# Attention: averages of two units in one step, four probability buffers, and the divide ahead of the next weighing

## The chip, the cores and the metric

The kernel runs on one core of a Trainium2 chip. The metric is the device time of one execution in microseconds (us), as the median of several runs. All times here are in us unless ns is written.

## What is computed

The kernel is a whole small network of four blocks over 16 sequences of 256 tokens with 128 channels: a block of cosines and a small feed-forward part, a routed feed-forward block, an attention block, and the routed block again. The change touches the attention block alone, whose core is:

```python
q, k, val = (proj(Wq), proj(Wk), proj(Wv))          # 16 heads of 8
R_hat = (1.0 + jnp.exp(vv)) / (1.0 + jnp.exp(vv - wv * R))
scores = jax.nn.relu(jnp.einsum('bhqd,bhkd->bhqk', q, k)) * R_hat[None]
scores = jnp.where(causal[None, None], -jnp.inf, scores)
attn = jax.nn.softmax(scores / np.sqrt(hd).astype(x.dtype), axis=-1)
ctx = jnp.einsum('bhqk,bhkd->bhqd', attn, val)
```

So for every sequence and head, 256 x 256 scores go through relu, a weighting by distance with the causal mask, a softmax, and a product with the values.

## The kernel before

The attention stage is the function `attend`. One sequence (here called a batch) is cut into six units. The first two are narrow: queries 0 to 127 against keys 0 to 127, eight heads each. The other four are wide: queries 128 to 255 against all 256 keys, four heads each. Every unit thus has 128 x 1024 scores. The 16 batches make 96 units. The list `UNITS` has the 12 units of two batches, u is a unit's place in it and g its number among the 96. The units of one batch and one query tile make a group: `ends` marks the last unit of a group (u = 1, 5, 7, 11) and `begins` the first (0, 2, 6, 8). All of these last units are odd and all first ones even.

A unit passes through these operations:

- `scores` (TensorE, L1073 for narrow units, L1081 and L1086 for wide ones) writes to one of two score banks, and waits until the unit two before it was weighed, which frees the bank.
- `relu` (ScalarE, L1210) for wide units only.
- `weigh` (VectorE) multiplies by the table and finds the maximum of each row: L1150 and L1155 for a narrow unit, L1159 (a small memset that begins it) and L1163 for a wide one. It writes to one of four buffers `weighted` and waits until the unit four before it was turned.
- `shift` (GpSimd, L1195) subtracts the maxima.
- `turn` (TensorE, L1096): eight transposes into two banks `turned_bank`, each free once `exp` of the unit before has read it.
- `exp` (ScalarE, L1217, two instructions) writes the probabilities to one of two buffers `probs`. It waits until the unit two before it was averaged.
- `average` (TensorE, L1116): sixteen matmuls in the trace (eight in the code) with 9 columns of weights each (8 values and a one for the sum). Four heads write to four strips of 32 partitions of `ctxT_bank`. The other operations of TensorE use the whole width.
- At the end of a group: `keep_ctxT` (ScalarE, L1227) copies `ctxT_bank` to SBUF, `turn_back` (TensorE, L1131) turns it with four transposes into `ctx_bank`, and `divide` (VectorE, L1175 reciprocal and L1177 product) divides by the sums. `turn_back` waits for `ctx_done`, the divide of the group before it, since there is one `ctx_bank`.

The order on each engine is written out by `in_steps`: at step s an engine runs its operations one after the other, each for the unit s minus its lag. TensorE has scores (lag 0), turn (4), average (5), turn_back (6). ScalarE has relu (0), exp (4), keep_ctxT (5). VectorE has weigh (0), divide (7), in this order within a step. GpSimd has shift (0). The engines wait for each other through semaphores that count finished units (`scored`, `weighted_done`, `shifted`, `turned`, `exped`, `averaged`) or finished groups (`ctxT_sbuf`, `turned_back`, `ctx_done`).

SP loads the inputs. Queries and keys of a batch (`load_stack`, L806 and L808, three DMAs each of 192 KB) go to one of two buffers, and values (L818) too. Those of a batch are loaded once the scores of the batch two before it are done (`scored` at a multiple of six), and values once that batch is averaged (`averaged` at a multiple of six). The narrow scores at the start of a batch (u = 0 and 6) wait for the queries and keys.

In the prediction, S4 and S5 are the scores of the third and fourth wide unit of a batch (fifth and last step).

Of the kernel before, what the change touches and what calls it, by code (L numbers as in the profile page):

```python
# [13 lines left out]
P = 128  # L14
# [964 lines left out]
def attend(nc, const, v_ones, table, q_dram, k_dram, places, ctx_out):  # L979
# [9 lines left out]
    UNIT = 8 * P  # L989
# [4 lines left out]
    with ExitStack() as stack:  # L994
        def sb(name, shape, dt=FP32):
            return stack.enter_context(nc.sbuf_tensor("t_" + name, shape, dt))

        def bank(name, n=1):
            return stack.enter_context(nc.psum_tensor("t_" + name, [P, 512 * n], FP32))

        def sem(name):
            return stack.enter_context(nc.semaphore("t_" + name))
# [5 lines left out]
        gate = sb("gate", [P, W])  # L1008
        near_table = sb("near_table", [P, NH, P])
        ctxT = [sb(f"ctxT{p}", [P, NH // PER * P]) for p in range(2)]  # L1010
        probs = [sb(f"probs{p}", [P, UNIT]) for p in range(2)]
        recs = [sb(f"rec{p}", [P, NH]) for p in range(2)]
        score_banks = [bank(f"score{p}", 2) for p in range(2)]
        turned_bank = [bank(f"turned{p}") for p in range(2)]
        ctxT_bank, ctx_bank = bank("ctxT_bank"), bank("ctx_bank")
        scored, relu_done, weighted_done, topped, shifted, turned, exped, averaged = (sem(n) for n in (
            "scored", "relu_done", "weighted_done", "topped", "shifted", "turned", "exped", "averaged"))
# [4 lines left out]
        def in_steps(eng, stages):  # L1022

            lags = max(lag for _, lag in stages)
            for s in range(NU):
                for f, lag in stages:
                    if s >= lag:
                        f(s - lag, s - lag, 0)  # L1030
            with eng.Fori(1, BATCH // 2) as i:
                for s in range(NU):
                    for f, lag in stages:
                        f(i * NU + (s - lag), (s - lag) % NU, i if s >= lag else i - 1)
            for s in range(TOTAL, TOTAL + lags):
                for f, lag in stages:
                    if s - lag < TOTAL:
                        f(s - lag, (s - lag) % NU, BATCH // 2 - 1)

        def first(g, n):  # L1040

            return isinstance(g, int) and g < n


        group = [2 * b + tile for b, tile, _, _ in UNITS]
        ends = [u + 1 == NU or group[u + 1] != group[u] for u in range(NU)]
        wide_before = [sum(tile for _, tile, _, _ in UNITS[:u]) for u in range(NU)]
# [13 lines left out]
        @block.tensor  # L1061
        def _(pe):
            def scores(g, u, pair):
                b, tile, head, heads = UNITS[u]
                keys = (tile + 1) * P
                out = score_banks[u % 2]
                if u % (NU // 2) == 0:
                    pe.wait_ge(stacked[b], (pair + 1) * STACK_LOADS)
                if not first(g, 2):
                    pe.wait_ge(weighted_done, g - 1)  # L1070
                if tile == 0:
                    for k in range(heads):
                        last = nc.tensor.matmul(out[:, k * P:(k + 1) * P], qs[b][:, head + k, 0:P], ks[b][:, head + k, 0:P],  # L1073
                                                start=True, stop=True, skip_group_check=True)
                    last.then_inc(scored, 1)
                    return
                for half in range(2):
                    per = heads // 2
                    own = out[:, half * 512:(half + 1) * 512].rearrange("p (h k) -> p h k", h=per)

                    nc.tensor.matmul(own[:, :, keys - P:keys], const["ident16"][:, :],  # L1081
                                     const["after"][:, :].unsqueeze(1).broadcast_to((P, per, P)),
                                     start=True, stop=False, skip_group_check=True)
                    for k in range(per):
                        h = head + half * per + k
                        last = nc.tensor.matmul(own[:, k, :], qs[b][:, h, tile * P:(tile + 1) * P],  # L1086
                                                ks[b][:, h, 0:keys], start=False, stop=True, skip_group_check=True)
                last.then_inc(scored, 1)

            def turn(g, u, pair):  # L1090
                pe.wait_ge(shifted, g + 1)
                for half in range(2):
                    if not first(g, 1):
                        pe.wait_ge(exped, g * 2 + (half - 1))
                    for j in range(4):
                        last = nc.tensor.transpose(turned_bank[half][:, j * P:(j + 1) * P],  # L1096
                                                   weighted[u % W][:, (half * 4 + j) * P:(half * 4 + j + 1) * P],
                                                   const["ident"][:, :])
                    last.then_inc(turned, 1)

            def average(g, u, pair):
                b, tile, head, heads = UNITS[u]
                blocks = tile + 1
                if u % (NU // 2) == 0:
                    pe.wait_ge(values_here[b], (pair + 1) * 16)
                if first(g, 1):
                    pe.wait_ge(bank_blank, 1)
                elif begins[u]:
                    pe.wait_ge(ctxT_sbuf, pair * 4 + group[u])
                pe.wait_ge(exped, g * 2 + 2)  # L1110
                for quad in range(heads // PER):
                    for j in range(blocks):
                        for k in range(PER):
                            h = head + quad * PER + k
                            n = (quad * PER + k) * blocks + j
                            last = nc.tensor.matmul(  # L1116
                                ctxT_bank[k * GAP:k * GAP + HD + 1, h // PER * P:(h // PER + 1) * P],
                                values[b][:, (j * NH + h) * (HD + 1):(j * NH + h + 1) * (HD + 1)],
                                probs[u % 2][:, n * P:(n + 1) * P], start=(j == 0), stop=(j == blocks - 1),
                                skip_group_check=True)  # L1120
                last.then_inc(averaged, 1)

            def turn_back(g, u, pair):
                if not ends[u]:
                    return
                done = pair * 4 + group[u]
                pe.wait_ge(ctxT_sbuf, done + 1)
                if not first(done, 1):
                    pe.wait_ge(ctx_done, done)
                for n in range(NH // PER):  # L1130
                    last = nc.tensor.transpose(ctx_bank[:, n * P:(n + 1) * P], ctxT[group[u] % 2][:, n * P:(n + 1) * P],  # L1131
                                               const["ident"][:, :])
                last.then_inc(turned_back, 1)

            in_steps(nc.tensor, ((scores, 0), (turn, 4), (average, 5), (turn_back, 6)))

        @block.vector
        def _(dve):
# [42 lines left out]

            nc.vector.memset(ctxT_bank[:, :], 0.0).then_inc(bank_blank, 1)
            dve.wait_ge(near_made, 1)
            in_steps(nc.vector, ((weigh, 0), (divide, 7)))

        @block.gpsimd
        def _(pool):
# [16 lines left out]
        @block.scalar  # L1204
        def _(act):
            def relu(g, u, pair):
                if UNITS[u][1] == 0:
                    return
                act.wait_ge(scored, g + 1)
                nc.scalar.activation(score_banks[u % 2][:, :], score_banks[u % 2][:, :], ACT.Relu).then_inc(relu_done, 1)  # L1210

            def exp(g, u, pair):
                if not first(g, 2):
                    act.wait_ge(averaged, g - 1)
                for half in range(2):
                    act.wait_ge(turned, g * 2 + (half + 1))
                    nc.scalar.activation(probs[u % 2][:, half * 512:(half + 1) * 512], turned_bank[half][:, :],  # L1217
                                         ACT.Exp).then_inc(exped, 1)

            def keep_ctxT(g, u, pair):  # L1220
                if not ends[u]:
                    return
                done = pair * 4 + group[u]
                act.wait_ge(averaged, g + 1)
                if not first(done, 2):
                    act.wait_ge(turned_back, done - 1)
                nc.scalar.copy(ctxT[group[u] % 2][:, :], ctxT_bank[:, :]).then_inc(ctxT_sbuf, 1)  # L1227

            in_steps(nc.scalar, ((relu, 0), (exp, 4), (keep_ctxT, 5)))
# [286 lines left out]
```

## Time and profile before

| | us |
|---|---|
| median of 3 runs | 837.19 (835.32 to 838.6) |
| profiled execution | 837.17 |
| its span on the core | 835.1 |
| attention stage in the span, about | 397 to 640 |

The times in a row are from the start of the span. "x8" is a number of instructions merged into one row, which then has the time from the first start to the last end. Behind it, in brackets, stands how long the engine was idle before, and what ended that. PE is TensorE's matmuls, PEld its weight loads, DVE is VectorE, ACT ScalarE, POOL GpSimd, SPq the queue of the sync engine. Matmuls are pipelined, so the next one starts before the one before has ended: the distance between starts tells what an operation costs TensorE.

### The profile page before, as it was taken

Reading aid. Unit: us, or ns where it says so; the run is one execution under the profiler, and the core shown is the slowest. Engines: PE = TensorE matmul, PEld = TensorE weight load, DVE = VectorE, ACT = ScalarE, POOL = GpSimd, SP = SyncE. Lnnn points to the kernel's source line nnn. Section 1 sums busy time; section 2 is a strip of 40 time slices with the busy share of each in tenths; the row PEclk is TensorE's granted clock in tenths of the full one; section 3 lists DMA queues with packets and bytes.
Section 4 is the critical chain, followed back from the end, with each engine's and each line's share of the span. In section 5 each row is a group of like instructions: output and inputs, shape, how many; then the busy total and the mean of one; then the engine's idle time right before and its main releaser. Section 6 shows DMA issues by size and latency. Waiting matters only on the chain. (4 is left out here: it accounts for less than half of the span.)

```text
span 835.1 us, 17197 instructions
## 1 busy us (share of the span) xinstructions
PE 560.9 (67%) x5170; PEld 457.0 (55%) x5171; DVE 480.7 (58%) x1659; ACT 394.0 (47%) x755; POOL 499.8 (60%) x497
## 2 busy tenths in 40 slices
PE   0098899710029995662799999999997820099980
PEld 0055557510029994331577777777776820099980
DVE  2378888359614441881777878788784950034422
ACT  1467776541014442353477777878775200034430
POOL 3556786217836664463777787878775617546660
PEclk9986767755559998796699999999999855589995
DMA  9970000001112221476123233232300001122216
GB/s 204 177 215 1 0 2 1 0 0 41 44 36 67 64 69 53 112 204 191 33 91 98 86 91 94 88 95 86 102 32 1 1 7 54 41 62 66 66 50 204
DMA packets 65650, 61.16 MB, mean 73 GB/s; under 512 B 6496, under 2 KB 58976, under 8 KB 63312
## 3 DMA queue, kind: packets, MB, share of 16 engines
q1 hardware_dynamic: 52624, 47.21, 22.4%
q0 software_dynamic: 4544, 9.35, 3.3%
q10 hardware_dynamic: 8448, 4.20, 1.8%
q8 instruction: 16, 0.26, 0.1%
q14 instruction: 18, 0.15, 0.1%
HBM read 35.49 MB, written 22.88 MB: 70 GB/s over the span
## 5 line engine op out<-in xcount | busy, mean ns | idle before, releaser
L1195 POOL TENSOR_TENSOR t_weighted<-t_weighted,t_top 128x1024 f32<-128x1024 f32 x96 | 181.1, 1894 | 51.8 <-DVE t_top L1155 36.3
L1217 ACT ACTIVATE t_probs<-t_turned 128x512 f32<-128x512 f32 x192 | 104.3, 601 | 17.9 <-PE t_turned L1096 17.9
L682 DVE COPY e_up_w<-w 128x512 f32 x78 | 33.4, 428 | 124.6 <-PE e_hid_bank L716 58.0
L653 POOL DMA_INDIRECT expert_out<-e_yt,e_number x78 | 84.2, 1079 | 34.6 <-issue 34.6
L1096 PE MATMUL t_turned<-ident,t_weighted 128*128 128x128 f32 x768 | 100.9, 274 | 0.5 <-ACT t_probs L1217 0.5
L708 PE MATMUL e_xT_bank<-ident,e_xt 128*128 128x128 f32 x78 | 22.9, 296 | 114.6 <-DMA e_xt<-slots 114.2
L533 POOL DMA_INDIRECT slots<-routed,slot x64 | 67.3, 1051 | 46.6 <-DVE slot L487 27.7
L1163 DVE CUSTOM_DVE_ANT_0 t_weighted<-t_score,table 128x256 f32<-128x256 f32 x256 | 93.3, 421 | 2.9 <-PE t_turned L1096 2.9
L1210 ACT ACTIVATE t_score<-t_score 128x1024 f32<-128x1024 f32 x64 | 65.3, 1020 | 54.1 <-PE t_score L1086 54.1
L716 PE MATMUL e_hid_bank<-e_xT,e_up_w 128*128 128x128 f32 x624 | 87.1, 285 | 0.3 <-DVE e_xT L671 0.3
L1096 PEld LDWEIGHTS t_turned<-ident,t_weighted 128*128 128x128 f32 x768 | 86.1, 141 | 2.2 <-POOL t_weighted L1195 0.8
L726 PE MATMUL e_y_bank<-w,e_hidT 128*128 x624 | 82.8, 276 | 0.0
L716 PEld LDWEIGHTS e_hid_bank<-e_xT,e_up_w 128*128 128x128 f32 x624 | 79.1, 199 | 1.8 <-issue 0.9
L634 ACT ACTIVATE e_hidT<-e_hid_bank 128x512 f32<-128x512 f32 x78 | 46.6, 597 | 64.7 <-PE e_hid_bank L716 64.7
L726 PEld LDWEIGHTS e_y_bank<-w,e_hidT 128*128 128x128 f32 x624 | 76.6, 193 | 0.1
L708 PEld LDWEIGHTS e_xT_bank<-ident,e_xt 128*128 128x128 f32 x78 | 11.4, 147 | 118.4 <-DMA e_xt<-slots 115.6
L1116 PE MATMUL t_ctxT_bank<-t_probs,values 128*9 128x128 f32 x1536 | 60.0, 274 | 0.2 <-ACT t_probs L1217 0.2
L634 ACT ACT_TABLE_LOAD x2 | 2.6, 1283 | 109.1 <-PEq L401 109.1
L363 PEld LDWEIGHTS a_ffn_bank<-w2T,a_hT 128*128 128x128 f32 x256 | 46.5, 282 | 12.0 <-issue 10.5
L354 PE MATMUL a_h_bank<-a_qT,w1T 16*128 16x512 f32 x64 | 48.4, 904 | 3.7 <-ACT a_qT L307 2.0
L363 PE MATMUL a_ffn_bank<-w2T,a_hT 128*128 128x128 f32 x256 | 49.1, 373 | 0.0
L1086 PE MATMUL t_score<-ks,qs 72*128 72x256 bf16 x256 | 47.6, 280 | 0.0
(198 smaller groups left out, 1106.7 us busy)
## 6 DMA issues: line engine op xcount, KB each, us to landing
qs<-query_parts SPq DMA_DIRECT2D x48, 192.0 KB
ks<-key_parts SPq DMA_DIRECT2D x48, 192.0 KB
slots<-blank SPq DMA_DIRECT2D x2, 2515.5 KB, 27.0
e_xt<-slots SPq DMA_DIRECT2D x78, 64.5 KB, 1.8
query_parts<-p_split_q SPq DMA_DIRECT2D x16, 192.0 KB, 2.7
key_parts<-p_split_k SPq DMA_DIRECT2D x16, 192.0 KB, 3.8
values<-v_ones SPq DMA_DIRECT2D x16, 144.0 KB, 2.1
x<-in_L_attn_a_x ACTq DMA_DIRECT2D x8, 256.0 KB, 8.5
```

Of the source, the lines that this page charges most:

```text
L363: last = nc.tensor.matmul(ffn_bank[c % 2][:, k * C:(k + 1) * C], hT[:, f, k * P:(k + 1) * P], const["w2T"][:, f, :], start=(f == 0 and k = ...
L533: nc.gpsimd.indirect_dma_start(out=slots_dram[:, :], out_offset=bass.IndirectOffsetOnAxis(ap=const["slot"][:, t:t + 1], axis=0), in_=route ...
L634: nc.scalar.activation(hidT[:, u % 2, :], hid_bank[u % 2][:, :], ACT.Gelu_apprx_tanh).then_inc(hid_sbuf, 1)
L653: nc.gpsimd.indirect_dma_start(out=y_dram[:, :], out_offset=bass.IndirectOffsetOnAxis(ap=number[:, u:u + 1], axis=0), in_=yt[:, u, :], in_ ...
L716: last = nc.tensor.matmul(hid_bank[u % 2][:, k * P:(k + 1) * P], up_w[u % 2][:, k * P:(k + 1) * P], xT[:, u % 2, :], start=True, stop=True)
L726: last = nc.tensor.matmul(y_bank[u % 2][:, 0:C], hidT[:, u % 2, k * P:(k + 1) * P], w["w2"][:, bass.ds(e * (NHC * C) + k * C, C)], start=( ...
L1096: last = nc.tensor.transpose(turned_bank[half][:, j * P:(j + 1) * P], weighted[u % W][:, (half * 4 + j) * P:(half * 4 + j + 1) * P], const ...
L1116: last = nc.tensor.matmul(ctxT_bank[k * GAP:k * GAP + HD + 1, h // PER * P:(h // PER + 1) * P], values[b][:, (j * NH + h) * (HD + 1):(j * ...
L1163: last = nc.vector.tensor_tensor_reduce(out=weighted[u % W][:, own], in0=score_banks[u % 2][:, own], in1=table[:, head + k, SEQ - keys:SEQ ...
L1195: nc.gpsimd.tensor_tensor(view, view, tops[u % W][:, 0:heads].unsqueeze(2).broadcast_to((P, heads, (tile + 1) * P)), ALU.subtract).then_in ...
L1210: nc.scalar.activation(score_banks[u % 2][:, :], score_banks[u % 2][:, :], ACT.Relu).then_inc(relu_done, 1)
L1217: nc.scalar.activation(probs[u % 2][:, half * 512:(half + 1) * 512], turned_bank[half][:, :], ACT.Exp).then_inc(exped, 1)
```

## The change

`probs` gets four buffers in place of two, and `exp` waits until the unit four before was averaged. At an even unit's step TensorE averages nothing; at an odd unit's step (u odd, which is step u + 5) it averages the even unit before it and then this one. `average_of` is the old `average`, unchanged but for the buffer number. On VectorE `divide` stands ahead of `weigh` in each step, with its lag of 7 as before.

```diff
-        probs = [sb(f"probs{p}", [P, UNIT]) for p in range(2)]
+        probs = [sb(f"probs{p}", [P, UNIT]) for p in range(4)]
...
-            def average(g, u, pair):
+            def average_of(g, u, pair):
...
-                                probs[u % 2][:, n * P:(n + 1) * P], start=(j == 0), stop=(j == blocks - 1),
+                                probs[u % 4][:, n * P:(n + 1) * P], start=(j == 0), stop=(j == blocks - 1),
                                 skip_group_check=True)
                 last.then_inc(averaged, 1)
+
+            def average(g, u, pair):
+
+                if u % 2 == 1:
+                    average_of(g - 1, u - 1, pair)
+                    average_of(g, u, pair)
...
-            in_steps(nc.vector, ((weigh, 0), (divide, 7)))
+            in_steps(nc.vector, ((divide, 7), (weigh, 0)))
...
             def exp(g, u, pair):
-                if not first(g, 2):
-                    act.wait_ge(averaged, g - 1)
+                if not first(g, 4):
+                    act.wait_ge(averaged, g - 3)
                 for half in range(2):
                     act.wait_ge(turned, g * 2 + (half + 1))
-                    nc.scalar.activation(probs[u % 2][:, half * 512:(half + 1) * 512], turned_bank[half][:, :],
+                    nc.scalar.activation(probs[u % 4][:, half * 512:(half + 1) * 512], turned_bank[half][:, :],
                                          ACT.Exp).then_inc(exped, 1)
```

## Rows read from the trace of the kernel before

**Rows 1.** The page: the span of the profiled execution.

```profile
span 835.1 us, 17197 instructions
```

**Rows 2.** Busy time in 20 us: length, PE, PEld, DVE, ACT, POOL, clock, DMA.

```profile
521.00:541.00 20.00, 19.27 (x267) 15.62 (x263) 16.34 (x71) 16.26 (x28) 16.69 (x9) 1.00 0.28 85
```

**Rows 3.** Timeline of TensorE, first scores of batches 3, 11 and 16.

```profile
426.60 0.62 PE L1073 MATMUL t_score<-ks,qs 72*128 72x128 bf16 x8 [0.64 <-DMA ks<-key_parts]
...
542.62 0.61 PE L1073 MATMUL t_score<-ks,qs 72*128 72x128 bf16 x8
...
614.95 0.61 PE L1073 MATMUL t_score<-ks,qs 72*128 72x128 bf16 x8
```

**Rows 4.** Timeline of TensorE, 523 to 534 us: start, duration, operation.

```profile
523.24 0.28 PE L1081 MATMUL t_score<-after,ident 128*128 128x256 bf16 x1
...
523.92 1.04 PE L1096 MATMUL t_turned<-ident,t_weighted 128*128 128x128 f32 x8
524.88 0.62 PE L1116 MATMUL t_ctxT_bank<-t_probs,values 128*9 128x128 f32 x16
525.44 0.28 PE L1081 MATMUL t_score<-after,ident 128*128 128x256 bf16 x1
...
528.13 0.61 PE L1073 MATMUL t_score<-ks,qs 72*128 72x128 bf16 x8
...
530.11 0.62 PE L1073 MATMUL t_score<-ks,qs 72*128 72x128 bf16 x8
...
532.89 0.63 PE L1131 MATMUL t_ctx_bank<-ident,t_ctxT 128*128 128x128 f32 x4 [0.73 <-DVE t L1177]
533.36 0.27 PE L1081 MATMUL t_score<-after,ident 128*128 128x256 bf16 x1
```

**Rows 5.** Waits from 370 to 640 us: total, times, longest.

```profile
PEld t_ctxT_bank L1116 <- issue: 15.9, 95, 0.2
...
PE t_ctx_bank L1131 <- DVE t L1177: 9.6, 14, 0.7
...
PE t_score L1073 <- DMA ks<-key_parts: 0.6, 1, 0.6
```

**Rows 6.** Instructions by line, 370 to 640 us: busy, mean ns, idle before.

```profile
L1116 PE MATMUL t_ctxT_bank<-t_probs,values 128*9 128x128 f32 x1536 | 60.0, 274 | 0.2 <-ACT t_probs L1217 0.2
```

**Rows 7.** Timeline of VectorE, 527 to 537 us.

```profile
527.69 0.06 DVE L1159 MEMSET t_gate<- 128x1 f32 x1 [0.89 <-ACT t_score L1210]
...
529.66 1.23 DVE L1150 SCALAR_TENSOR_TENSOR t_weighted<-t_score,t_near_table 128x1024 f32<-128x1024 f32 x1 [0.47 <-PE t_turned L1096]
...
532.05 0.25 DVE L1175 RECIPROCAL t_rec<-t_ctx_bank 128x16 f32<-128x16 f32 x1
...
532.68 1.23 DVE L1150 SCALAR_TENSOR_TENSOR t_weighted<-t_score,t_near_table 128x1024 f32<-128x1024 f32 x1
...
535.40 0.06 DVE L1159 MEMSET t_gate<- 128x1 f32 x1 [0.24 <-ACT t_score L1210]
...
536.82 0.25 DVE L1175 RECIPROCAL t_rec<-t_ctx_bank 128x16 f32<-128x16 f32 x1
```

**Rows 8.** Timeline of ScalarE, the relus of the third and fourth wide unit.

```profile
524.12 1.01 ACT L1210 ACTIVATE t_score<-t_score 128x1024 f32<-128x1024 f32 x1 [0.20 <-PE t_score L1086]
...
526.46 1.06 ACT L1210 ACTIVATE t_score<-t_score 128x1024 f32<-128x1024 f32 x1
```

**Rows 9.** Timeline in batch 1: a wide weighing begins; scores that waited for it.

```profile
404.45 0.06 DVE L1159 MEMSET t_gate<- 128x1 f32 x1
...
405.95 0.40 PE L1081 MATMUL t_score<-after,ident 128*128 128x256 bf16 x1 [1.18 <-DVE t_top L1163]
```

**Rows 10.** Timeline of SP's queue: the first load DMA for batches 3 and 11.

```profile
410.20 0.80 SPq L806 DMA_DIRECT2D qs<-query_parts  x1
...
526.82 0.77 SPq L806 DMA_DIRECT2D qs<-query_parts  x1
```

**Rows 11.** Busy time in 0.5 us, the columns of rows 2; last is GB/s.

```profile
540.50:541.00 0.50, 0.50 (x7) 0.50 (x5) 0.50 (x5) 0.50 (x3) 0.50 (x1) 1.00 0.09 33
```

## The prediction

> **What bounds the kernel now.** I read the page first (how long the span is [rows 1]), then the busy times of a stretch of the attention stage, then the chain in that stretch engine by engine. The edit touches nothing outside the attention stage. There TensorE works 19.27 of 20 us at its higher clock, 2.4 GHz (granted 1.00), while VectorE, ScalarE and GpSimd work 15.6 to 16.7 of 20 [rows 2]. So the reader should see one full engine and three that are about 80% full, each of which can take over once TensorE gets shorter.
>
> The stage repeats every batch of six units (two narrow, then four wide). From the narrow scores of batch 3 at 426.60 to those of batch 16 at 614.95 are 13 batches [rows 3], 14.49 us each. I write one batch out from TensorE's order [rows 4]. Wide scores to turn: 523.92 - 523.24 = 0.68. Turn to average: 0.96. Average to the next scores: 0.56. A turn back: 533.36 - 532.89 = 0.47; rounded up to 0.48. A narrow step of scores, turn and average takes 530.11 - 528.13 = 1.98, so narrow scores cost 0.46. Sum: 2 x 0.46 + 4 x 0.68 + 6 x 0.96 + 6 x 0.56 + 2 x 0.48 = 13.72. The rest is the wait of the second turn back for VectorE's divide, 0.73 in this batch [rows 4], 9.6 us in 14 batches [rows 5]: 14.45, which agrees.
>
> **Part 1, two averages in one step.** The distances of starts give what a switch between the averages' strips and full-width matmuls costs. Sixteen average matmuls of 0.274 each occupy 0.62 [rows 4, 6], so their starts are (0.62 - 0.27) / 15 = 0.023 apart and sixteen take 0.37; yet 0.56 passes before the next scores start. Eight turns last 1.04, so starts are 0.11 apart and eight take 0.88; yet 0.96 passes before the average. So going into an average and out of it costs 0.08 + 0.19 = 0.27, and the weight loads show the same as idle time ahead of each average that nothing released: 95 times, 15.9 us [rows 5]. Two averages back to back have one such pair of gaps instead of two. The second costs 0.37 if the gap vanishes and 0.56 + 0.08 = 0.64 if it stays; I take 0.37, since within an average matmuls of different heads already follow each other at that spacing. Three pairs save 3 x 0.27 = 0.81: TensorE's own sum becomes 12.91.
>
> The number of matmuls, weight loads and semaphore increments is the same. The even unit is averaged one step later; its probabilities now have two more buffers, and exp's wait for `averaged` asks for a unit that was averaged at least two steps earlier, so ScalarE waits for it no more than now: nothing. All groups end on odd units, so the copy of ctxT and the turn back keep their steps. SP's waits on `averaged` ask for multiples of six, which odd units complete: nothing moves there but with the step itself.
>
> **Part 2, the divide first.** Its duration stays: from the reciprocal to the next weighing 532.68 - 532.05 = 0.63 [rows 7]. Its place moves ahead of the weighing of its step. The turn back of the next group then finds it long done, and the 0.73 goes. But the same 0.63 now stands twice in front of a weighing: before the first narrow one and before the first wide one. What is queued behind it on VectorE is that weighing, and behind that GpSimd's shift and TensorE's scores two steps later.
>
> **What is late next: VectorE's loop.** TensorE alone would give 12.91, but scores of the third wide unit (S4) need the score bank that the first wide unit's weighing frees. Let x be the start of S4. S5 then starts at x + 0.68 + 0.96 + 0.93 = x + 2.57 (the pair of averages lies in this step; now it is x + 2.20). Relu starts 0.88 after scores (524.12 - 523.24) [rows 8]: x + 3.45; ScalarE is free by x + 3.22, where the relu started in this batch, so here it is the scores that hold it. The weighing starts 1.23 after the relu (527.69 - 526.46) [rows 7, 8]: x + 4.68. It frees VectorE after 1.42 (536.82 - 535.40): x + 6.10. Divide: x + 6.73. Two narrow weighings at 2.39 each (529.66 to 532.05): x + 11.51. Divide: x + 12.14. From the beginning of a wide weighing to scores that wait for its end, 405.95 - 404.45 = 1.50 [rows 9]: the next S4 at x + 13.64. So VectorE's loop gives 13.64 a batch, and TensorE stands idle for most of the difference to 12.91.
>
> **And the loads of q and k.** They are issued once a batch, 526.82 being 1.38 after S5 [rows 4, 10], and needed by the narrow scores two batches on. Their traffic is at its end about 541.0 [rows 11], 15.6 after S5; the narrow scores at 542.62, 17.2 after S5, start without a wait for them [rows 3]. So they land between 15.6 and 17.2 after S5. Batch 3 did wait 0.64 for them [rows 3]. In the new order the narrow scores would be ready at S5 + 0.68 + 0.88 + 0.48 = S5 + 2.04 in the next batch. If they wait d for the load, landing = 2.04 + P + d, where P is the batch. Narrow weighing needs its buffer turned, 529.66 - 528.13 = 1.53 after the scores, so it starts at x + 4.61 + d + 1.53; that passes the x + 6.73 above once d is over 0.59, and then P = 13.05 + d. With the middle of the bounds, 16.4: d = 0.65, P = 13.70. With 15.6, P is 13.64; with 17.2, P = 14.10. I take 13.70, since no row is nearer to one end than to the other.
>
> The load's rows leave 1.6 us open between last traffic and first use. The Trainium skill ("DMA: Bandwidth & Descriptors", the section Anatomy of one DMA) fits a fixed cost of about 2.0 us to a DMA, on another issuing path than SP's, and puts most of it down to the receipt after the last byte. By that rule the load would land near the upper end, and the sum would be 5.6 us of gain instead of 10.8, as in (b) below; the trace agrees only in part, because not all of 2 us fits before 542.62.
>
> **The sum.** 14.49 - 13.70 = 0.79 over the 13 batches: 10.3 us. Batches 1 and 2 give nothing, since batch 3 waits for the first load, issued at 410.20 before any average. Behind batch 16, S5 and its weighing come about 0.9 sooner, and the last pair of averages runs one behind the other, 0.4 later: 0.5 (bounds 0 and 1). In all 10.8. The profiled execution took 837.17, 2 us over its span [rows 1], and the median of the three runs is 837.19, the same: 826.4 us.
>
> **Rivals.** (a) Both loops are looser than I think and TensorE is the bound. Loads that land at 15.6 still hold P: P + d = 13.52 and P = 12.91 + d give P = 13.2, 17.3 us of gain, 820. For it: TensorE is the full engine now. Against: the first wide weighing started at 535.40 now, only 0.24 after VectorE had come free, so there is hardly slack to take. (b) The loads land late, at 17.2: P = 14.10, 5.6 us, 831.6. (c) The change does not do what it says: the gap belongs to each unit's average (its wait for `exped`), not to the change between kinds. Then TensorE's sum stays 13.72, VectorE's loop is 13.91, and with loads P + d = 14.36 and P = 13.72 + d give 14.04: 6.4 us, 830.8. (d) Slower: loads of successive batches collide. The first one took 16.3 from issue at 410.20 until its scores could go at 426.5 [rows 3, 10]; with the 1.38, 17.7 after S5. At P = 13.70 a load begins while up to 2.1 us of the one before is still under way (it lasts up to 15.8). If that is added in full, landing is 19.8 after S5, 2P = 19.8 - 2.04 + 13.05, P = 15.4: 13 x 0.92 = 12 us slower, 849. It decides from a landing 18.0 after S5 (2P = 2 x 14.49). Against: one wait of 0.6 for k is all that the waits show [rows 5].
>
> **How the numbers follow.** Forecast 0.58, (a) 0.12, (b) 0.14, (c) 0.08, (d) 0.05, and 0.03 for something else that gives about no change. Over or under 0.5% (4.2 us, about what a measurement can tell from no change) lie 833.0 and 841.4. The forecast, (a), (b) and (c) are faster, though (b) and (c) are within 2 us of the bound, so 0.05 of them goes to the same: faster 0.87, same 0.09, slower 0.04. The range runs from (a) to (b), and a little past each, since the three runs of before lie within 1.9 us of their median: 819.5 to 832.5.
>
> **What would show it.** Right: the idle time of average weight loads falls from 95 times to about 48; the wait of turn back for the divide is gone; narrow scores start 13.5 to 13.9 apart per batch; TensorE's rows show in its place short waits of wide scores (S4) for VectorE's weighing and of narrow scores for the loads, together about 0.8 a batch. Shift, exp and relu keep their durations. Wrong: scores 13.2 apart or less (TensorE bound); a gap between the two averages of a pair (c); narrow scores that wait over 1 us for k at each batch, (b) or (d).

## The result, and the profile after

The changed kernel took 829.73 us (median of 12 runs, 825.91 to 833.88), the kernel before in the same set 837.71 (12 runs). The ratio is 0.9916 (95%: 0.9893 to 0.9940), or 7.0 us less; one run of the kernel before took 977.39 and is left out of it. The forecast was 826.4, 10.8 less. The direction and the range held, and the forecast gain was half as large again as the measured one.

The profiled execution took 828.15, with this span (page, its first line):

```profile
span 826.0 us, 17223 instructions
```

That is 9.1 under [rows 1]. From the first scores of the attention stage to the first transposes of the next stage are 241.88 before and 235.13 after, so 6.75 of the 9.1 lie where the edit is. The other 2.3 lie outside it, where nothing was edited. That part of the span varies: it is 590.9 in this execution of the changed kernel and 593.1 in the one profiled as its control below, and 588.5 to 597.1 in the eight profiled executions with these query loads. So the stage and its batch say more than one span.

The waits in the stage, 395 to 640 us (engine, operation and line, what it waited for: us in total, times, longest):

```profile
PE t_score L1073 <- PEq L826: 15.1, 1, 15.1
PEld t_ctxT_bank L1116 <- issue: 8.0, 48, 0.2
PEld t_score L1081 <- DVE t_top L1169: 7.0, 16, 1.7
PE t_score L1073 <- DMA ks<-key_parts: 7.0, 12, 0.9
PE t_score L1081 <- DVE t_top L1169: 2.6, 5, 1.2
```

Against [rows 5]: the weight loads of averages stand idle 48 times instead of 95, and the wait of turn back for the divide is gone from the list. In its place narrow scores wait for keys in 12 batches of 14 instead of one, and wide scores wait for VectorE's weighing. The busy times of the same 20 us as [rows 2], in the same columns, show the same: TensorE now stands idle for 1.02, nearly all of it in two waits for keys, where it stood 0.73 in one wait for the divide.

```profile
521.00:541.00 20.00, 18.98 (x273) 16.22 (x272) 16.68 (x58) 15.57 (x26) 15.49 (x9) 1.00 0.41 106
```

The narrow scores of batches 3 and 16, from the timeline of TensorE, beside [rows 3]:

```profile
424.16 0.62 PE L1073 MATMUL t_score<-ks,qs 72*128 72x128 bf16 x8 [0.58 <-DMA ks<-key_parts]
...
605.96 0.61 PE L1073 MATMUL t_score<-ks,qs 72*128 72x128 bf16 x8
```

(605.96 - 424.16) / 13 = 13.98 a batch, against 14.49 before and 13.70 forecast. The 13 batches give 13 x 0.51 = 6.6 us, nearly all that the stage gained. The part ahead of batch 3 is 0.26 shorter (28.78 against 29.04), and the part behind the first scores of batch 16 is no shorter (24.55 against 24.49).

One batch, from S4 (530.93) to the next S4 (544.96), in TensorE's order:

```profile
530.93 0.28 PE L1081 MATMUL t_score<-after,ident 128*128 128x256 bf16 x1
...
531.61 1.14 PE L1096 MATMUL t_turned<-ident,t_weighted 128*128 128x128 f32 x8
532.69 1.06 PE L1116 MATMUL t_ctxT_bank<-t_probs,values 128*9 128x128 f32 x32
533.68 0.28 PE L1081 MATMUL t_score<-after,ident 128*128 128x256 bf16 x1
...
534.36 1.04 PE L1096 MATMUL t_turned<-ident,t_weighted 128*128 128x128 f32 x8
535.23 0.60 PE L1137 MATMUL t_ctx_bank<-ident,t_ctxT 128*128 128x128 f32 x4
536.39 0.62 PE L1073 MATMUL t_score<-ks,qs 72*128 72x128 bf16 x8 [0.56 <-DMA ks<-key_parts]
536.84 1.04 PE L1096 MATMUL t_turned<-ident,t_weighted 128*128 128x128 f32 x8
537.82 1.06 PE L1116 MATMUL t_ctxT_bank<-t_probs,values 128*9 128x128 f32 x32
538.81 0.62 PE L1073 MATMUL t_score<-ks,qs 72*128 72x128 bf16 x8
539.27 1.04 PE L1096 MATMUL t_turned<-ident,t_weighted 128*128 128x128 f32 x8
540.15 0.60 PE L1137 MATMUL t_ctx_bank<-ident,t_ctxT 128*128 128x128 f32 x4
540.58 0.27 PE L1081 MATMUL t_score<-after,ident 128*128 128x256 bf16 x1
...
543.21 0.28 PE L1081 MATMUL t_score<-after,ident 128*128 128x256 bf16 x1
...
543.88 1.04 PE L1096 MATMUL t_turned<-ident,t_weighted 128*128 128x128 f32 x8
544.96 0.28 PE L1081 MATMUL t_score<-after,ident 128*128 128x256 bf16 x1
```

Read the distances of starts, for they also show waits that leave no bracket. A turn takes 0.87 to 0.88 where scores or turn back follow it (534.36, 539.27), so the 1.08 from 543.88 to S4 holds a wait of 0.20, and the 1.08 from 531.61 to its average, with a turn drawn 1.14 long instead of 1.04, holds 0.11 more than the 0.97 of the others. Turn back to narrow scores is 0.44 where they needn't wait, here 1.16: a wait of 0.72 for the load, though the bracket says 0.56. Without these three the batch is 14.03 - 0.20 - 0.11 - 0.72 = 13.00. This is TensorE's own time with pairs, as against 13.72 before.

VectorE in the same batch. Narrow weighing now stands behind a divide, and so does the wide one at 543.40. But the divide is over at 537.79 (537.16 + 0.63), and the narrow weighing at 537.92 comes 1.53 after its scores at 536.39, so it is the late scores that hold it here:

```profile
537.16 0.25 DVE L1181 RECIPROCAL t_rec<-t_ctx_bank 128x16 f32<-128x16 f32 x1
...
537.92 1.22 DVE L1156 SCALAR_TENSOR_TENSOR t_weighted<-t_score,t_near_table 128x1024 f32<-128x1024 f32 x1
...
540.35 1.23 DVE L1156 SCALAR_TENSOR_TENSOR t_weighted<-t_score,t_near_table 128x1024 f32<-128x1024 f32 x1
...
542.75 0.25 DVE L1181 RECIPROCAL t_rec<-t_ctx_bank 128x16 f32<-128x16 f32 x1
...
543.40 0.06 DVE L1165 MEMSET t_gate<- 128x1 f32 x1
```

### The profile page after: what moved, and what is told of

Same layout as the page of the kernel before. It is cut to its first block and busy times, and to the rows that moved or that the text cites. A ratio compares the mean times of both kernels' runs of the same rounds, so it can differ in the third digit from the quotient of the medians.

```text
span 826.0 us, 17223 instructions
## 1 busy us (share of the span) xinstructions
PE 553.5 (67%) x5170; PEld 461.2 (56%) x5171; DVE 477.1 (58%) x1659; ACT 394.2 (48%) x755; POOL 499.4 (60%) x497
## 5 line engine op out<-in xcount | busy, mean ns | idle before, releaser
L1096 PE MATMUL t_turned<-ident,t_weighted 128*128 128x128 f32 x768 | 103.1, 278 | 0.5 <-ACT t_probs L1223 0.4
L1116 PE MATMUL t_ctxT_bank<-t_probs,values 128*9 128x128 f32 x1536 | 51.1, 273 | 0.2 <-ACT t_probs L1223 0.2
L354 PE MATMUL a_h_bank<-a_qT,w1T 16*128 16x512 f32 x64 | 46.6, 876 | 3.1 <-ACT a_qT L307 1.6
```

Of the source, the lines that this page charges most:

```text
L1116: last = nc.tensor.matmul(ctxT_bank[k * GAP:k * GAP + HD + 1, h // PER * P:(h // PER + 1) * P], values[b][:, (j * NH + h) * (HD + 1):(j * ...
```

## The experiments

Three theories stood against each other. The forecast's: pairs shorten TensorE, the divide ahead removes a wait, VectorE's loop and the loads take over. The second: the pairs do nothing here, and all comes from the divide. The third: the loads alone hold the changed kernel. P is the batch length, (scores of batch 16 - scores of batch 3) / 13 in the profile. All ratios are to the kernel before in the same set.

**One part at a time.** Pairs with the old order on VectorE:

```diff
-            in_steps(nc.vector, ((divide, 7), (weigh, 0)))
+            in_steps(nc.vector, ((weigh, 0), (divide, 7)))
```

> Only the paired averages with four probability buffers; the divide stays behind the weighing. My theory (a batch is held by VectorE's weighing loop and by the loads, not by TensorE's own 12.9 us): the turn back in the second narrow step is ready 0.8 to 0.9 us earlier than now and the divide is not, so what the pairs save is handed to the wait for the divide: a batch of about 14.2 us against 14.49, 2 to 5 us faster in all (ratio 0.994 to 0.998), and the wait of turn back for the divide grows from 0.7 to about 1.5 per batch. Rival (the two parts are worth what they take off TensorE's order, 0.81 and 0.73 per batch, in proportion): ratio 0.995 and a wait that stays 0.7.

Measured: 1.0033 (1.0009 to 1.0057), P 14.59. A miss: not a small gain but a small loss. The timeline of TensorE shows where the pairs' 0.72 goes:

```profile
529.00 0.63 PE L1137 MATMUL t_ctx_bank<-ident,t_ctxT 128*128 128x128 f32 x4 [0.84 <-DVE t L1183]
```

In the whole stage these waits are:

```profile
PE t_ctx_bank L1137 <- DVE t L1183: 11.9, 14, 0.9
```

They were 9.6 in the kernel before [rows 5]. The divide ends when VectorE's first narrow weighing and the divide itself are done, however early TensorE comes, so the earlier turn back only waits longer: from the turn at 541.56 to the turn back at 543.46 are 1.90, 1.02 over a turn, against 0.73 before. Waits for exp add the rest: in the batch from 538.58, turns stand 0.11 over 0.97 ahead of two averages, and a turn begins 0.23 late. 13.00 + 1.02 + 0.45 = 14.47, and that batch took 14.46. The mean is 14.59, since some batches also wait for the load, up to 0.69 by the distances of starts. In this one profile the stage is 242.66, 0.8 longer than before.

The kernel before with only the divide moved:

```diff
-            in_steps(nc.vector, ((weigh, 0), (divide, 7)))
+            in_steps(nc.vector, ((divide, 7), (weigh, 0)))
```

> Only the divide ahead of the weighing; single averages, two probability buffers. My theory: TensorE's order is 13.72, VectorE's loop 13.4 to 13.5, and the loads hold the batch at about 14.04 (their landing 16.4 after S5): 5 to 6 us faster, ratio 0.992 to 0.994, so the divide alone brings more than half of what both bring, and the narrow scores wait 0.2 to 0.5 for k in most batches. Rival (in proportion): half of the gain of both, ratio 0.996.

Measured: 0.9922 (0.9886 to 0.9957), P 13.96, stage 233.75. This is all of the gain of the full change, with one line. The wait of turn back is gone; TensorE's own 13.72 is left, and waits for the loads of 0.2 a batch on average (the distance from turn back to narrow scores over 0.49). So the second theory holds for this kernel.

**The loads.** Each of the three query DMAs of a batch writes the same 8 rows three times, from a repeated source. Each is split in three DMAs of 8 rows:

```diff
-        eng.dma_start(qs[b][rows, :, :].rearrange("p h n -> p (h n)"),
-                      q_dram[bass.ds(n, 1), r, :, :].broadcast_to((PARTS, HD, wide))).then_inc(stacked[b], 16)
+        for a in range(PARTS):
+            own = slice((r * PARTS + a) * HD, (r * PARTS + a + 1) * HD)
+            eng.dma_start(qs[b][own, :, :].rearrange("p h n -> p (h n)"),
+                          q_dram[bass.ds(n, 1), r, :, :].rearrange("o d w -> (o d) w")).then_inc(stacked[b], 16)
...
-STACK_LOADS = 2 * PARTS * 16
+STACK_LOADS = (PARTS + 1) * PARTS * 16
```

> The changed kernel, but each load of queries is issued as three DMAs of eight rows instead of one broadcast DMA; same data. If the loads are slow because few DMA engines carry the broadcast (traffic in the tail goes on at 74 GB/s, a share of 0.2), they land several us sooner and the waits for k (12 times, 7.0 us) vanish. My theory: VectorE's loop then holds the batch at 13.8 to 13.9 instead of 14.0, so 2 to 4 us off the changed kernel (ratio to before 0.987 to 0.990). Rival (loads are the true bound and VectorE's loop has slack): a batch of 13.2 or less, ratio 0.980 to 0.983.

> The kernel before with the same split of the query loads. Both theories: only batches 3 and 4 wait for loads now, so 0.5 to 1.5 us faster, ratio 0.998 to 1.000. If it is faster by more than 3 us, loads matter in a way that the waits don't show.

> The changed kernel itself, as the control of this set. Both theories: ratio 0.990 to 0.993 to the kernel before.

Measured: changed with split loads 0.9838 (0.9806 to 0.9870), P 13.73, both better than expected. Before with split loads 0.9934 (0.9911 to 0.9957), P 14.47. The control, the changed kernel again, 0.9945 (0.9918 to 0.9973), P 13.98; its interval overlaps that of the first measurement, though it lies a little over what was expected. So earlier loads bring 0.25 a batch to the changed kernel and none to the batch of the one before. The waits of the changed kernel with split loads, as above (lines are two further on):

```profile
PE t_score L1083 <- DVE t_top L1171: 6.9, 15, 1.2
...
PE t_score L1075 <- DMA ks<-key_parts: 0.5, 2, 0.3
```

The third theory falls: once the loads are out of the way, VectorE's loop holds at 13.73. That the kernel before gained 0.7%, 5.5 us, at an equal P was not expected. I had left out that `load_stack` also loads the first two batches, ahead of the stage. TensorE's wait for its first scores is shorter in every profile with split loads (12.6 to 13.0, six profiles) than without (14.6 to 16.9, eight profiles). The first line is of the changed kernel, the second of it with split loads:

```profile
PE t_score L1073 <- PEq L826: 15.1, 1, 15.1
...
PE t_score L1075 <- PEq L828: 12.6, 1, 12.6
```

So about 2.5 us of every ratio with split loads come from the start of the stage and not from its batches. For the kernel before, 2.0 there and 1.1 in the stage (240.79 against 241.88) make 3.1 of the 5.5; the rest is within what the time outside the stage varies by, and no run settles it.

**The divide alone, without load waits:**

> Divide first and split query loads, single averages. My theory: the pair of averages in the step of S4 makes VectorE's loop longer (S5 comes later) by about what the loop can spare, so pairs bring nothing on top of the divide: this one has a batch of 13.72 to 13.75 (TensorE's own order), the same as with the pairs and split loads (13.73), and ratio 0.983 to 0.986. Rival (pairs are worth their 0.8 per batch once loads are out of the way): a batch of 14.0 or more, ratio 0.989 or above.

Measured: 0.9806 (0.9764 to 0.9847), P 13.73. Busy times of 521 to 541 us:

```profile
521.00:541.00 20.00, 20.00 (x282) 16.21 (x275) 17.59 (x66) 15.88 (x27) 16.34 (x9) 1.00 0.61 97
```

TensorE is full, and P is its own order of [rows 4]. So single averages, with TensorE as the bound, and pairs, with VectorE's loop as the bound, come to the same 13.73; the stages, 231.03 and 230.75, agree too. In this order of steps the pairs are worth nothing even where loads hardly hold.

**Making room for the pairs.** If pairs are averaged a step later, with turn back and divide a step later too, S4 and S5 have no pair of averages between them:

```diff
-            in_steps(nc.tensor, ((scores, 0), (turn, 4), (average, 5), (turn_back, 6)))
+            in_steps(nc.tensor, ((scores, 0), (turn, 4), (average, 6), (turn_back, 7)))
...
-            in_steps(nc.vector, ((divide, 7), (weigh, 0)))
+            in_steps(nc.vector, ((divide, 8), (weigh, 0)))
...
-            in_steps(nc.scalar, ((relu, 0), (exp, 4), (keep_ctxT, 5)))
+            in_steps(nc.scalar, ((relu, 0), (exp, 4), (keep_ctxT, 6)))
```

> The changed kernel with split query loads, and average, copy of ctxT, turn back and divide one step later (lags 6, 6, 7, 8). The pair of averages then stands behind S5 and not between S4 and S5. My theory: S5 comes 0.9 to 1.0 earlier in VectorE's loop (1.56 to 1.8 behind S4 instead of 2.75), the loop falls to about 12.7, and TensorE's own order, 13.0 to 13.2, is the bound unless loads hold it at 13.4 to 13.6: 2 to 8 us off the changed kernel with split loads, ratio 0.973 to 0.981. Rival (the loop isn't what holds a batch, or loads alone do): ratio 0.983 to 0.985, as with the pairs in their old place.

Measured: 0.9961 (0.9928 to 0.9993), P 14.52, a miss. The waits name what I had left out of the step that moved:

```profile
PE t_score L1075 <- DMA ks<-key_parts: 11.4, 10, 1.9
```

SP's queue is in order: its wait for `averaged`, ahead of the values, now comes a step later, and the query and key loads are queued behind it. They are issued 3.68 and 4.03 after S5 in turn, where they were issued 1.02 and 1.28 after it in the changed kernel with split loads. S5 itself comes 0.88 sooner after S4 (1.76 against 2.64), which leaves 1.8 to 1.9. The other way keeps the lags but divides narrow groups behind the weighing, so that one divide leaves VectorE's loop (`divide_wide` and `divide_narrow` are `divide` for the groups of one query tile alone):

```diff
-            in_steps(nc.vector, ((divide, 7), (weigh, 0)))
+            in_steps(nc.vector, ((divide_wide, 7), (weigh, 0), (divide_narrow, 7)))
```

> The changed kernel with split query loads, where only the divide of wide groups stands ahead of the weighing; that of narrow groups (in the step of the first wide unit) stands behind it as before. My theory: it takes 0.63 out of VectorE's loop, nobody waits for that divide, so a batch falls from 13.73 to 13.2 to 13.5: ratio 0.975 to 0.981. Rival: the divides' place is indifferent apart from the turn back's wait, ratio 0.983 to 0.985.

Measured: 0.9808 (0.9769 to 0.9846), P 13.70, a miss for the batch, with 2.9 us of waits for keys in 8 batches. Where the loop is loosened the loads hold again.

Then the late pairs with SP's order mended, so that the queries and keys of a batch don't stand behind the wait for the averages (`next_stack` and `next_values` hold the two waits with their loads; the lags and the split loads are as above):

```diff
-            with nc.sync.Fori(1, BATCH // 2) as i:
-                for b in range(2):
-                    sp.wait_ge(scored, i * NU + (NU // 2) * (b - 1))
-                    load_stack(sp, b, i * 2 + b, qs, ks, stacked, q_dram, k_dram)
-                    sp.wait_ge(averaged, i * NU + (NU // 2) * (b - 1))
-                    load_values(sp, b, i * 2 + b, values, v_ones, values_here)
...
+            next_stack(0, 1)
+            next_stack(1, 1)
+            next_values(0, 1)
+            with nc.sync.Fori(2, BATCH // 2) as i:
+                next_stack(0, i)
+                next_values(1, i - 1)
+                next_stack(1, i)
+                next_values(0, i)
+            next_values(1, BATCH // 2 - 1)
```

> As e7, but SP issues the queries and keys of a batch ahead of the values load whose wait for the averages stood in front of them. In e7 that wait put the loads about 1.9 us later and scores waited 11.4 us for k. My theory: the waits shrink and a batch falls from 14.5 to 13.2 to 13.5 (TensorE's order with pairs is 13.1, a load of 14 us overlaps the next one): ratio 0.972 to 0.979, faster than the split loads with single averages (0.981). Rival (loads can't follow each other faster than about every 13.7 us): a batch of 13.6 to 13.8, ratio 0.980 to 0.984.

Measured: 0.9760 (0.9713 to 0.9808), 818.38 us against 836.34: the best here, ahead of both kernels. P is 13.41, and its stage takes 225.28 against 235.13. Its waits:

```profile
PE t_score L1094 <- DVE t_top L1182: 1.2, 1, 1.2
...
PE t_score L1086 <- DMA ks<-key_parts: 0.9, 3, 0.4
```

Here the pairs are worth something at last: 13.73 - 13.41 = 0.32 a batch over the divide alone with split loads, and 231.03 - 225.28 = 5.8 us of the stage. The two kernels also differ in the lags and in SP's order, and no run has single averages with those. That this would not help them is an argument and not a measurement: with single averages TensorE was full at 13.73, and neither lags nor SP's order take anything off its operations.

**Without most of the loads.** These three load only one of 16 heads of queries and keys in the loop (batches 3 on), so they leave out most of the transfer and compute with what lies in the buffers:

```diff
-                    load_stack(sp, b, i * 2 + b, qs, ks, stacked, q_dram, k_dram)
+                    load_stack(sp, b, i * 2 + b, qs, ks, stacked, q_dram, k_dram, heads=1)
```

> The changed kernel, but in the loop each load of queries and keys moves one of 16 heads (the other 15 keep the data of the first two batches), so that scores wait for no load. My theory (VectorE's loop S4, S5, relu, weighing, divide, two weighings, divide, weighing, S4): 13.65 to 13.8 per batch and a wait of S4 for the first wide weighing in every batch, ratio 0.981 to 0.986. Rival (loads alone held the changed kernel): TensorE's order, 13.0 to 13.2 per batch, ratio 0.972 to 0.977.

> Small loads as in e10, and average, copy, turn back and divide one step later, SP's order as in e9. My theory: the pair no longer lies in VectorE's loop, so TensorE's order is the bound: 13.1 to 13.2 per batch, ratio 0.973 to 0.978. Rival (the loop isn't made longer by the pair): as e10.

> Small loads as in e10, pairs in their place, and only the divide of wide groups ahead of the weighing. My theory: 0.63 less in VectorE's loop, 13.0 to 13.2 per batch, ratio 0.972 to 0.977, S4 no longer waits for the weighing. Rival: as e10.

Measured: the changed kernel 0.9883 (0.9839 to 0.9927), P 13.72. Late pairs 0.9800 (0.9755 to 0.9845), P 13.31. Mixed divide 0.9840 (0.9794 to 0.9886), P 13.41. The ratios rest on four runs each, and all three are above what was expected. These kernels start the stage with the loads of the kernel before and lack the 2.5 us of the split ones: the changed kernel's stage is 230.72 here and 230.75 with split loads, at 0.9883 and 0.9838. So I go by P. By P the last two are misses too. In the changed kernel without loads every batch shows the same wait of S4 for the weighing (timeline of TensorE, then the waits):

```profile
528.91 0.28 PE L1081 MATMUL t_score<-after,ident 128*128 128x256 bf16 x1 [0.47 <-DVE t_top L1169]
```

```profile
PE t_score L1081 <- DVE t_top L1169: 7.8, 15, 1.2
```

The turn ahead of it starts at 527.40, so S4 comes 1.51 after it, 0.63 over a turn: 13.00 + 0.63 + 0.11 (the turn that waits for exp) = 13.74. VectorE's loop alone therefore gives 13.72. The late pairs without loads draw TensorE as full:

```profile
521.00:541.00 20.00, 19.96 (x294) 17.41 (x283) 17.51 (x58) 16.31 (x28) 16.38 (x9) 1.00 0.07 22
```

Yet P is 13.31 and not 13.00. The timeline holds the same two short waits without brackets, 0.20 ahead of the last wide scores (turn at 530.65, scores at 531.73) and 0.11 in a turn. A busy share of 99.8% is no proof that TensorE is the bound.

**All profiles side by side.** The wait is TensorE's idle time ahead of the first scores of the stage; the stage runs from there to the first transposes of the next one.

| kernel | wait | stage | P |
|---|---|---|---|
| before | 15.0 | 241.88 | 14.49 |
| before, split loads | 13.0 | 240.79 | 14.47 |
| pairs alone | 14.6 | 242.66 | 14.59 |
| divide alone | 15.6 | 233.75 | 13.96 |
| changed | 15.1 | 235.13 | 13.98 |
| changed again | 15.5 | 234.60 | 13.98 |
| changed, split loads | 12.6 | 230.75 | 13.73 |
| divide alone, split loads | 12.8 | 231.03 | 13.73 |
| mixed divide, split loads | 12.7 | 229.98 | 13.70 |
| late pairs, split loads | 12.6 | 240.15 | 14.52 |
| the same, SP's order mended | 12.8 | 225.28 | 13.41 |
| changed, small loads | 15.4 | 230.72 | 13.72 |
| late pairs, small loads | 15.3 | 224.50 | 13.31 |
| mixed divide, small loads | 16.9 | 226.39 | 13.41 |

## Why the prediction was right, and what was mis-sized

**What bounded the kernel before.** Right: 13.72 is TensorE's own order (13.73 when nothing is waited for), and 0.73 was the wait for the divide.

**Part 1, the pairs.** The term was 3 x 0.27 = 0.81, measured 13.72 - 13.00 = 0.72. The second average costs 0.99 - 0.56 = 0.43 instead of 0.37. Rival (c), that the gap belongs to each unit, wanted 0.64 there; it falls with that and with the idle weight loads, 95 times to 48. It takes the rows to see this: its 830.8 lies nearer to the measured 829.73 than the forecast's 826.4. But what it was worth in place is not 0.72: moving the divide alone gives the same ratio and the same P within 0.02. The text named VectorE's loop and the loads as next, which was right, but it never made the sum for the divide alone. Its own terms (TensorE's 13.72 and the landing at 16.4, as in rival (c)) give about 14.04 for that, and so leave the pairs 0.34 of the 0.79. Measured, the pairs brought none of the 0.51. The change would have come out the same without them, so the range that held is no evidence for part 1; in this the forecast was lucky.

**Part 2, the divide.** Right. The wait is gone, and its 0.73, less what the next limits take back, is the whole of the gain.

**VectorE's loop.** Forecast 13.64, measured 13.72 (without loads). The mis-sized term: S4 to S5 is 2.64 there, 0.07 over 2.57, mostly from the pair's 0.99 instead of 0.93.

**The loads.** In the batch shown, the load was done when its scores went at 536.39. The S5 that released it began at 519.78, so it landed by 16.6 after S5; the middle of the bounds was 16.4. The waits of batches 4 to 16 average 0.63, forecast 0.65. I had weighed the Trainium skill ("DMA: Bandwidth & Descriptors", Anatomy of one DMA) for a landing near the upper end, 17.2. The trace of the kernel before settles it: for the load issued at 526.82 the last packet ends at 541.19, and its semaphore moves last at 541.82. That is 16.4 after S5, and 0.63 after the last packet, so the fixed cost of about 2.0 that the page fits for the other issuing path was not paid here behind the last packet. So the middle of the bounds, taken for want of a nearer row, was right. Rival (b) did not come as it was told: only 2 of the 13 waits are over 1 us. Its batch of 14.10 is nearer to 13.98 than the forecast's 13.70, for the reason given below. Rival (d), colliding loads, did not come either.

**The step that failed** is "passes the x + 6.73 above once d is over 0.59, and then P = 13.05 + d". It has the right form and a constant 0.26 too small, and it takes one d for all batches. The d does vary, from 0 to 1.08: SP issues 1.02 or 1.39 after S5 in turn, and a load takes 14.6 to 15.8 from its first issue to its last semaphore update. The batches of the changed kernel show it. Behind a batch that waited long, P is 13.31 plus the next wait: 424.16 to 438.41 is 14.25 with a wait of 0.93, and 438.41 to 451.72 is 13.31 with none. The 0.26 is half between S4 and the narrow scores (535.67 without their wait, less 530.93, is 4.74, not 4.61: exp's wait, and the pair) and half behind them (544.96 - 537.92 = 7.04, not 6.91: weighings of 2.43 and 2.40, a divide of 0.65, 1.56 to S4). Behind a batch with no wait for the load, S4 waits longer for VectorE, and that comes on top: 451.72 to 466.50 is 14.78 = 13.00 + 0.66 for S4 + 0.10 for a turn behind exp + 1.02 for the load. With a mean wait of 0.63 the law gives 13.94, and the few batches with short waits bring it to 13.98. In the control the waits for the load average 0.50, with five of 13 under 0.1 where the first profile has two, and P is 13.98 all the same: 0.17 a batch over the law, as S4 waits longer in more batches. Put into the sum: 0.28 a batch less than forecast, 13 x 0.28 = 3.6 us, most of the difference between 10.8 and 7.0.

**The end of the stage.** The sum gave 0.5 to what lies behind batch 16, and measured it is nothing (24.55 against 24.49); 0.26 came ahead of batch 3, where nothing was forecast.

**Rival (a)**, TensorE as the bound, did not come: 13.2 or less was reached by no kernel here, even without most of the loads. (Its 13.52 should be 15.6 - 2.04 = 13.56; its P stays 13.2.)

**The expectations that missed.** Ratios with split loads: I counted the batches and not the start of the stage. Mixed divide with split loads: expected 13.2 to 13.5, measured 13.70, for the loads still held. Pairs alone: I counted the time that TensorE saves, though the wait behind it has its end set by VectorE. Late pairs: I counted the step that moved on TensorE, ScalarE and VectorE, and not SP's wait for it. Late pairs with small loads: expected 13.1 to 13.2, measured 13.31, by the two short waits. Mixed divide with small loads: expected 13.0 to 13.2, measured 13.41, where S4 waits no more (beyond the first batches) and turns wait for exp instead (1.7 us in 4 visible waits). Nothing was run to show what those turns would need.

## What to carry to other kernels

When a change has two parts and the bound moves, make the sum for each part alone as well: the part that removes a wait may take all that the next limit leaves. Time saved ahead of a wait is worth nothing if another engine sets the wait's end. When an operation moves by a step, list every engine's waits on its semaphore, the load queue's too, and what is queued behind each of them in order. When an experiment edits a helper, look at every place that calls it: the split loads also shortened the start of the stage.

## What the runs showed of the hardware

**A load spread over more DMA engines hardly ran faster.** Stretches of 13 us, each with 1.18 MB, the size of one load: before (528 to 541) and with split query loads (changed kernel, 521 to 534), as packets, MB and share of 16 DMA engines:

```profile
q1 hardware_dynamic: 188, 1.18, 31.6%
```

```profile
q1 hardware_dynamic: 251, 1.18, 60.9%
```

The share doubles, but a load takes nearly as long. From its first issue to the last update of its semaphore it takes 15.1 on average in the kernel before and 14.3 with split loads, and 15.3 and 14.5 in the changed kernel. Its 144 packets of 8 KB take 0.32 us each in the median before and 0.92 with split loads: with more of them under way at a time, each is slower. So it was only in small part the engines' number that held the load, and what else holds it no run shows. The Trainium skill ("DMA: Bandwidth & Descriptors", Why a DMA increments its semaphore by 16 and not by 1) says that a DMA uses as many of 16 engines as divide the slowest dimensions of both sides, which for a source repeated three times would be three. The trace agrees: late in a load before (534 to 540) the share is 0.18 to 0.21, which is about 3 of 16 engines. So do the updates of the load's semaphore in the trace, 51 for every load before and 120 for every split one. The same section of the Trainium skill says that each engine used adds one update and that the issuing sequencer writes the rest at once. Three engines for a query DMA, eight for a split one and twelve for a key DMA (24 rows) then give 3 x 4 + 3 x 13 = 51 and 9 x 9 + 3 x 13 = 120.

**The switch between averages and full-width matmuls.** Going into an average and out of it costs 0.08 + 0.19, and between two averages of a pair about 0.06 of it stays (0.43 against 0.37), which I had taken as nothing. The idle weight loads go from 95 to 48 with the pairs.

**Short waits hide.** Waits of up to about 0.2 leave no bracket in the timeline and no dent in the busy time of an engine whose drawn ends overlap the next start, and they made 0.31 a batch here. Only the distances of starts show them.
